# Loops of sixty units, logits from split factors, and a ring of two units for v

### What does this kernel compute?

```python
B, H, W, C = 2, 256, 256, 256; K = 3; S = 2; heads = 8     # all float32
g = group_norm(x, G=32)
pooled = g.reshape(B, h, 2, w, 2, C).mean of each 2x2 block   # h = w = 128
a = pooled @ attn_w.T + attn_b                              # 648 logits a position
a = softmax(a.reshape(B, h*w, heads, 9, 9) * hd**-0.5, axis=-1)
cols = unfold(g, 3x3, stride 2, pad 1)                      # 9 taps a position
v = einsum('blpi,poi->blpo', cols, conv_w)                  # 256 -> 256 for each tap
o = einsum('bnlpq,bnlqd->bnlpd', a, v)                      # mix 9 taps by attention
y = fold(o, 3x3, stride 2, pad 1) @ proj_w.T + proj_b
return x + y
```

### What was edited?

Three parts. The loop body holds 60 steps instead of 6, so each of the two loops has 2 iterations. The logits' factors are split into high and low fp32r parts like those of the convolution: the weights once at the start, the pooled rows in every unit (a copy on ScalarE, a subtraction on VectorE), and the logits are three products added in PSUM, 12 matmuls a unit. `vtok` is a ring of two units: the eviction of a unit's second row also writes into the other slot, and waits until the copies of the unit before have landed, which are issued in the same step, where it waited for those of the unit before that.

```diff
-BODY = 6
+BODY = 60
...
-    with eng.Fori(0, 20) as i:
+    with eng.Fori(0, 120 // BODY) as i:
...
-        wa = sb("wa", [P, 2, NA])
+        wah = sb("wah", [P, 2, NA], F32R)
+        wal = sb("wal", [P, 2, NA], F32R)
...
-        vtok = sb("vtok", [P, 3, Q, C])
+        vtok = sb("vtok", [P, 2, Q, C])
...
-        pooled = sb("pooled", [P, 2, 2, P])
+        ph = sb("ph", [P, 2, 2, P], F32R)
+        pl = sb("pl", [P, 2, 2, P], F32R)
+        pooled = sb("pooled", [P, 2, P])
...
         def move_v(eng, t, first, last):
-            k, r = ring(t, 2), ring(t, 3)
+            k = ring(t, 2)
...
-                src = vtok[lo:hi, r].rearrange("p q c -> p (q c)")
+                src = vtok[lo:hi, k].rearrange("p q c -> p (q c)")
...
             def logits(t):
                 k = ring(t, 2)
-                wait(pe, s_pu, lin(t, 1, 1))
+                wait(pe, s_pl, lin(t, 1, 1))
                 wait(pe, s_sm, lin(t, SM, 1 - SM))
                 for n in range(2):
-                    for a in range(2):
-                        last = nc.tensor.matmul(psl[:, n, 0:NA // 2], pooled[:, k, a],
-                                                wa[:, a, n * (NA // 2):(n + 1) * (NA // 2)],
-                                                start=(a == 0), stop=(a == 1))
+                    terms = [(p_part, w_part, a) for a in range(2)
+                             for p_part, w_part in ((pl, wah), (ph, wal), (ph, wah))]
+                    for m, (p_part, w_part, a) in enumerate(terms):
+                        last = nc.tensor.matmul(psl[:, n, 0:NA // 2], p_part[:, k, a],
+                                                w_part[:, a, n * (NA // 2):(n + 1) * (NA // 2)],
+                                                start=(m == 0), stop=(m == len(terms) - 1))
                 last.then_inc(s_l, 1)
...
             def v_out(t, i):
-                k, bank = ring(t, 3), (ring(t, 2) + i) % 2
+                k, bank = ring(t, 2), (ring(t, 2) + i) % 2
...
                 if i == 2:
-                    wait(act, s_vg[ring(t, 2)], pairs(t, VD))
+                    wait(act, s_vg[1 - k], pairs(t + -1, VD, VD))
...
-                    nc.scalar.activation(vtok[:, (k + 1) % 3, 3 * ki], psv[:, bank, C:2 * C], ACT.Copy,
+                    nc.scalar.activation(vtok[:, 1 - k, 3 * ki], psv[:, bank, C:2 * C], ACT.Copy,
...
                 wait(act, s_l, lin(t, 1, -1))
+                wait(act, s_pl, lin(t, 1))
                 for a in range(2):
-                    last = nc.scalar.activation(pooled[:, k, a], psx[:, a * P:(a + 1) * P], ACT.Identity,
+                    last = nc.scalar.activation(pooled[:, a], psx[:, a * P:(a + 1) * P], ACT.Identity,
                                                 scale=pscale[:, b, a:a + 1], bias=pbias[:, b, a:a + 1])
                 last.then_inc(s_pu, 1)
+                wait(act, s_pu, lin(t, 1, 1))
+                nc.scalar.activation(ph[:, k], pooled[:], ACT.Copy).then_inc(s_ph, 1)
...
+            def pooled_lo(t):
+                k = ring(t, 2)
+                wait(dve, s_ph, lin(t, 1, 1))
+                nc.vector.tensor_tensor(pl[:, k], pooled[:], ph[:, k].bitcast(F32),
+                                        ALU.subtract).then_inc(s_pl, 1)
...
                 if here:
                     y_out(t, 0)
                     y_out(t, 1)
+                if present(t + 4):
+                    pooled_lo(t + 4)
                 if behind:
                     res_add(t + -1, 0)
```

More of the change, by code:

```diff
@@ L32 @@
 KJ_AT = (1, 2, 0)
-W_DMAS = 6
+W_DMAS = 5
 ZEROED = 7
@@ L142, in build @@
             "p (a i j c) -> p a i j c", a=2, i=3, j=3)
+        wat = y3[:].rearrange("p k a j r -> p (k a j r)")[:, 0:2 * NA].rearrange("p (a f) -> p a f", a=2)
         avgm = half[:].rearrange("p q f -> p (q f)")[:, 0:P]
@@ L168, in build @@
         s_wl = sem("s_conv_weights_lo")
+        s_w3 = sem("s_logit_weights")
+        s_wah = sem("s_logit_weights_hi")
+        s_wal = sem("s_logit_weights_lo")
         s_zero = sem("s_zeroed")
@@ L190, in build @@
         s_pu = sem("s_pooled_evacuated")
+        s_ph = sem("s_pooled_hi")
+        s_pl = sem("s_pooled_lo")
         s_l = sem("s_logits")
@@ L250, in _ @@
             stat_tiles(0)
-            sp.dma_start(wa[:], attn_wt.rearrange("(a p) f -> p a f", p=P)).then_inc(s_w, 16)
+            sp.dma_start(wat, attn_wt.rearrange("(a p) f -> p a f", p=P)).then_inc(s_w3, 16)
             sp.dma_start(wp[:], proj_wt.rearrange("(a p) o -> p a o", p=P)).then_inc(s_w, 16)
@@ L320, in _ @@
             nc.gpsimd.memset(tlf[:, 0:2 * NS], 0.0).then_inc(s_zero, 1)
-            nc.gpsimd.memset(y3[:], 0.0).then_inc(s_zero, 1)
             nc.gpsimd.memset(vzero[:], 0.0).then_inc(s_zero, 1)
@@ L327, in _ @@
             nc.gpsimd.memset(vtok[:, 0, 0:Q:3], 0.0).then_inc(s_zero, 1)
+            pool.wait_ge(s_wah, 1)
+            nc.gpsimd.tensor_tensor(wal[:], wat, wah[:].bitcast(F32), ALU.subtract).then_inc(s_wal, 1)
+            pool.wait_ge(s_wal, 1)
+            nc.gpsimd.memset(y3[:], 0.0).then_inc(s_zero, 1)
             pool.wait_ge(s_st, STAT_DONE)
@@ L542, in _ @@
             nc.scalar.activation(wvh[:], wvt, ACT.Copy).then_inc(s_wh, 1)
+            act.wait_ge(s_w3, 16)
+            nc.scalar.activation(wah[:], wat, ACT.Copy).then_inc(s_wah, 1)
             for b in range(B):
```

### Where does the old version spend its time?

How to read it: one execution, slowest core, us unless ns; L and a number is a source line. 1 busy time by engine, 2 the same in 40 slices (tenths; PEclk the granted TensorE clock), 3 DMA queues, 4 the chain that set the end, 5 groups by cost and what they waited for, 6 DMA issues and landing times.

```text
span 5013.0 us, 150328 instructions
## 1 busy us (share of the span) xinstructions
PE 4410.0 (88%) x56848; PEld 3640.3 (73%) x56848; DVE 3715.9 (74%) x6996; ACT 1597.7 (32%) x3334; POOL 2274.7 (45%) x1807
## 2 busy tenths in 40 slices
PE   0002999999999999999999999999999999999998
PEld 0002878888787888778878878888788888788886
DVE  7987767777777777777777877777777777677775
ACT  0001333333333333333333333333333333333332
POOL 0002445545555445454445555554444555444553
PEclk9999999999999999999999999999999999999999
DMA  9785878888888888888888888888888888878886
GB/s 362 307 344 177 233 225 229 231 230 233 229 228 230 233 233 230 228 227 227 227 229 238 232 238 222 229 235 233 228 227 233 230 228 231 229 224 236 231 231 170
DMA packets 1000698, 1179.80 MB, mean 235 GB/s; under 512 B 416580, under 2 KB 863944, under 8 KB 995784
## 3 DMA queue, kind: packets, MB, share of 16 engines
q1 hardware_dynamic: 715400, 607.59, 41.1%
q0 software_dynamic: 110656, 402.70, 24.5%
q10 hardware_dynamic: 174080, 160.50, 14.6%
HBM read 627.02 MB, written 220.18 MB: 169 GB/s over the span
## 4 chain that ended last, share of the span: by engine, by line
PE 83%; DMA 5%; DVE 5%; issue 4%; SPq 2%; DVEq 0%; ACT 0%; POOL 0%; ACTq 0%
PE psv L426 31%; PE psc L468 21%; PE psp L479 18%; PE psl L452 12%; DMA agvg<-in_x 4%; DVE res L617 2%; SPq L231 1%; DMA agvg<-vtok 1%; PE psx L488 1%; DVE slab L617 1%; DVE slab L624 1%; SPq L288 0%; DVE quart L694 0%; DVE agvg L653 0%; DVEq L617 0%
## 5 line engine op out<-in xcount | busy, mean ns | idle before, releaser
L468 PE MATMUL psc<-agvg 126*32 126x78 f32 x40960 | 1163.3, 253 | 104.9 <-issue 92.0
L426 PE MATMUL psv<-wvh,xl 128*128 128x256 f32 (+1 forms) x3072 | 1231.0, 401 | 6.9 <-ACT vtok L562 4.2
L468 PEld LDWEIGHTS psc<-agvg 126*32 126x32 f32 x40960 | 978.5, 113 | 281.2 <-issue 234.0
L369 POOL TENSOR_TENSOR res<-res,pb 128x1024 f32<-128x1024 f32 (+1 forms) x256 | 629.0, 2457 | 1159.7 <-DVE res L726 1141.1
L426 PE MATMUL psv<-wvl,xh 128*128 128x256 f32 (+1 forms) x3072 | 1044.6, 340 | 20.2 <-issue 20.2
L426 PE MATMUL psv<-wvh,xh 128*128 128x256 f32 (+1 forms) x3072 | 1042.7, 339 | 0.0
L479 PE MATMUL psp<-wp,y 128*128 128x256 f32 x4096 | 995.7, 386 | 2.1 <-DVE res L726 2.1
L479 PEld LDWEIGHTS psp<-wp,y 128*128 128x128 f32 x4096 | 756.9, 190 | 149.9 <-issue 45.6
L562 ACT ACTIVATE vtok<-psv,vscale 128x256 f32<-128x256 f32 x768 | 339.4, 476 | 1427.6 <-PE psv L426 811.8
L717 DVE TENSOR_TENSOR y<-psc,y 128x156 f32<-128x156 f32 x1016 | 297.0, 292 | 640.4 <-PE psc L468 639.2
L566 ACT ACTIVATE vtok<-psv,vscale 128x256 f32<-128x256 f32 x768 | 364.5, 475 | 1229.6 <-PE psv L426 1229.4
(11 more groups left out here) (70 smaller groups left out, 4060.6 us busy)
## 6 DMA issues: line engine op xcount, KB each, us to landing
agvg<-in_x SPq DMA_DIRECT2D x32, 4096.0 KB, 12.7
slab<-in_x POOLq DMA_DIRECT2D x256, 512.0 KB, 6.2
xraw<-in_x SPq DMA_DIRECT2D x512, 256.0 KB, 4.8
res<-in_x POOLq DMA_DIRECT2D x254, 512.0 KB, 7.2
out_y<-res POOLq DMA_DIRECT2D x254, 512.0 KB, 4.2
agvg<-vtok ACTq DMA_DIRECT2D x1024, 126.0 KB
agvg<-vtok SPq DMA_DIRECT2D x1024, 126.0 KB
scr_probs<-tl SPq DMA_DIRECT2D x256, 324.0 KB
```

The lines of the kernel that those rows point to most:

```text
L369: nc.gpsimd.tensor_tensor(tile, tile, pb[:].unsqueeze(1).unsqueeze(1).broadcast_to([P, 2, n, C]), ALU.add).then_inc(s_rb, 1)
L426: last = nc.tensor.matmul(psv[:, bank, at * C:(at + n) * C], x_part[:, k, 2 * a + row, first:first + P], w_part[:, a, ki, kj].rearrange("p ...
L468: last = nc.tensor.matmul(psc[part, s % 2, n // 4, 3 * GR * (g - g0):3 * GR * (g - g0 + 1)], vg[0:KP, k, g, n * HD:(n + 1) * HD], probs[:, n],
```

### How fast was the old version?

| what | value |
|---|---|
| median of 3 runs | 5011.14 us (5003.59 to 5012.19) |
| profiled execution, its own time | 5014.58 us |
| its span | 5013.0 us |
| busy, TensorE matmuls (PE) | 4410.0 us, 88% |
| busy, TensorE weight loads (PEld, overlap PE) | 3640.3 us, 73% |
| busy, VectorE (DVE) | 3715.9 us, 74% |
| busy, ScalarE (ACT) | 1597.7 us, 32% |
| busy, GpSimd (POOL) | 2274.7 us, 45% |
| granted TensorE clock, mean | 0.989 of full speed |
| chain that ended last | PE 83%, DMA 5%, DVE 5%, issue 4% |
| its largest lines | psv L426 31%, psc L468 21%, psp L479 18%, psl L452 12% |

### What was predicted before the run?

TensorE was taken to set the pace, some 97% busy at about 17 us a unit. 5011 less 101 (loop edges) less 100 (logits) gave 4810; about 25 for the ring made 4835 us, between 4785 and 4930.

### Faster or slower?

Run time went up by 7.2%.

The changed kernel takes 5366.42 us (median of 4 runs, 5361.92 to 5372.89); the kernel before took 5007.36 us. The ratio is 1.0719, with a 95% interval of 1.0700 to 1.0738: slower by about 360 us, where some 170 us less had been forecast.

A forecast was written before the change was run, and what follows sets the result against it.

The forecast's parts named there:

- Loop edges, 101 us: TensorE's issue waits at 40 loop iterations, 92.0 + 20.2 us; four iterations remain, so nine tenths, about 101 us, come off.
- Logits on TensorE, 0.4 us a unit: Logits matmuls up to the second convolution matmul: 2.52 us becomes 2.13 us, saving about 100 us over 256 units.
- What is added is small on engines with room: Added per unit: a 0.5 us copy on ScalarE and a 0.4 us subtraction on VectorE, taken as small.
- Landing is likely within a microsecond: ScalarE's second-row eviction waits for v's copies, landing soon after SyncE's last issue or the eviction's old start; adds about 25 us.
- strongest case for the other side: Copies land 3 us later than assumed, the wait loops into the next unit: 18 us a unit, about 5070 us; slower 0.10.

### Why was the prediction wrong?

The forecast was 4835 us and faster; the kernel took 5366.42 us, 359 us more than the one before. The main cause of the measured outcome is a loop of waits longer than TensorE's unit, and there are two of them. The first: the new subtraction for the pooled rows' low part stands in the middle of VectorE's order and waits there for a copy that ScalarE makes only behind the issue of its five copies of v, so softmax, exponential and ScalarE's next unit all start later. With the ring of three put back this loop takes 18.4 us in the round that was read and 18.9 us on average. The second: with a ring of two, the second-row eviction waits for the copies of the unit before, which stand behind the softmax in SyncE's queue, and the exponential stands behind that eviction. With the subtraction moved behind the first half of the softmax this loop takes 17.6 us in the round that was read and 18.3 us on average. With long loop bodies alone a unit takes 17.1 us on average, and the changed kernel's takes 19.0 us.

That the early place and the ring each cost time is shown by undoing them. Two things behind that are read from traces only. In the first loop the subtraction not only waits: in the kernel with the ring of three it takes 2.5 us on average instead of 0.42 us, while GpSimd works, and no run separates the wait from that hold-up. The course of the second loop is read from chains of waits; the one run that was to open it, by issuing SyncE's copies ahead of the store of the probabilities, took 5173.21 us, as long as without, because the store then stood just ahead of the loads that read it back and closed a new loop in SyncE's queue.

Loop bodies of 60 steps alone took 4871.86 us. With the rest of the change the times in us were:

| split logits on top of the long loops | ring of three | ring of two |
|---|---|---|
| none | 4871.86 | 5071.66 |
| subtraction late in VectorE's order | 4890.74 | 5174.84 |
| subtraction where the change puts it | 5319.19 | 5366.42 (the change) |

(The two ring-of-three kernels with split logits leave out the weights' low part, for room, with the same matmuls, and write two softmax steps in place; what that does to the time no run shows.) The early subtraction costs 428 us with a ring of three, and the ring of two costs 200 us without split logits and 284 us with the late subtraction. Together, with split logits, they cost 476 us (5366.42 less 4890.74), less than the sum, as is to be expected where a unit waits for the longer of two loops. Hence undoing the ring alone gives back 47 us, moving the subtraction alone gives back 192 us, and only both bring the time below that of before.

Point by point:

- Loop edges, 101 us: right in kind, and too small. The long bodies alone saved 137 us (from 5008.52, the kernel before as measured beside it, to 4871.86). The term was nine tenths of TensorE's listed waits on issue, 68 waits and 112 us, and TensorE's idle time did fall by about that, 113 us. Left out was the clock: in the kernel before it fell 18 times behind such stalls to half of full speed, for 82 us in all, and with the long bodies once, for 3.4 us; by estimate that is at most 39 us more.
- Logits on TensorE, 0.4 us a unit: right to 0.02 us in the unit that was read, 2.52 us to 2.11 us where 2.13 us was forecast. But the gain never reached the end. Even with both loops undone the time was 4890.74 us against 4871.86 us without split logits, two ratios whose intervals overlap. There TensorE idles 28 us in every 1000 again, and its chain passes through the landing of v's copies and the combine that waits for them (86.5 us in 97 waits). That is read from the trace; no run took this limit away.
- "What is added is small on engines with room": this step failed, and it cost the most. The busy time that was added is small, but the engine works in order, and the early place alone cost 428 us. The prediction priced the subtraction at 0.4 us, and did not ask when its input would be there or what would run beside it. In the changed kernel VectorE idles 972 us before it, and it takes 2.31 us in the median. The trace of before would have told of both. ScalarE came to the pooled rows at 2034.97, when VectorE had begun its first residual addition at 2032.67, so an operation set ahead of that addition must hold it up:

```profile
2032.67 0.69 DVE L726 TENSOR_TENSOR res<-psp,res 128x512 f32<-128x512 f32 x1 [1.18 <-PE psp L479]
...
2034.97 0.81 ACT L581 ACTIVATE pooled<-psx,pbias,pscale 128x128 f32<-128x128 f32 x2
```

And two VectorE operations of one shape there, 128x288 out of the softmax, have medians of 0.46 us at one place and 2.65 us at another.
- "Landing is likely within a microsecond", so 25 us for the ring: the mechanism was named and its size was wrong. In the chains that were read, 4.6 to 7.3 us pass from the last issue until the copies land; over all 243 waits of the eviction for them in the changed kernel it is 2.6 to 7.6 us from the last issue to the eviction, 4.5 us in the median. The ring alone cost 200 us. The row of before could not give the landing, since the eviction there waited for TensorE. The prediction's strongest case for the other side, landing 3 us later, a loop of 18 us and about 5070 us, has the right loop. That the ring of two without split logits measured 5071.66 us is in part luck, since the case was meant for the whole change; with split logits and the late subtraction it was 5174.84 us.

The Trainium skill, "DMA: Bandwidth & Descriptors", section on the anatomy of one DMA, gives a fixed cost of about 2.0 us per DMA, without the moving of the data, for the queue of GpSimd. The traces here have more than that figure between the last issue on SyncE's queue and the landing (4.5 us in the median of the changed kernel, whose DMA engines are 78% busy), and the measurement decides.

### What carries over to other kernels?

Price an added operation by when its inputs are ready at the place it is given in its engine's order, and by how long like operations take at that place; then follow that wait round through every engine until it comes back to itself: if the round is longer than a unit of the bounding engine, it sets the time, even where the engines on it are mostly idle. Before taking a buffer from a ring, add up the round that the smaller ring closes, with the landing of transfers taken from a chain of waits and not guessed. When two such rounds exist, undoing one alone can show little, as the 47 us for the ring did here, so the two must be undone together before either is cleared.

### What did the runs show of the hardware?

The new subtraction on VectorE takes 414 ns at its shortest, but its median in the changed kernel is 2308 ns and its longest 3968 ns. Three lines of that kernel's timeline show what it meets:

```profile
2091.57 2.36 DVE L692 TENSOR_TENSOR pl<-pooled,ph 128x256 fp32r<-128x256 f32 x1 [3.66 <-ACT ph L602]
```

```profile
2090.39 2.00 POOL L348 TENSOR_TENSOR xraw<-xraw,gmean 128x1024 f32<-128x1024 f32 x1
2092.34 1.30 POOL L359 TENSOR_TENSOR slab<-slab 128x512 f32<-128x512 f32 x1
```

It starts while GpSimd's first operation runs and ends at 2093.93, 0.29 us after GpSimd's second, which ended at 2093.64. The Trainium skill, "SBUF — State Buffer", section "Who interferes with whom", says that a VectorE instruction with two inputs in SBUF and a GpSimd instruction that reads SBUF exclude each other, and that the second to come blocks. This trace agrees: an operation of 0.4 us took 2.36 us, and in the kernel where it stands behind the first half of the softmax, with the ring of two, its median is 418 ns. The hold-up can move to a neighbour: with the ring of three and the late subtraction, the subtraction for x's low part takes 2.88 us on average, where it takes 1.27 us in the changed kernel.
